# A graph kernel in which u is made by two products of 256 columns instead of three of 128, and added up by ACT and DVE

### Which function is being tuned?

```python
# block 0: eight Euler steps on the graph, then layernorm
h = einsum('bnd,ed->bne', x, fc_in_w) + fc_in_b
for _ in range(8):
    ax = einsum('nm,bmd->bnd', adj, h)
    f = sigmoid(alpha)[:, None] * 0.5 * (ax - h) + h @ w_eff - h + x
    h = h + f / 8
x1 = layernorm(x + h)
# block 1: attention over edges, softmax among edges of one src, then layernorm
Xq, Xv = x1 @ W_lin.T, x1 @ W_val.T
e = sum(leaky_relu(Xq[src] + Xq[dst]) * a) + log(adj[src, dst] + 1e-8)
attn = softmax of e over the edges with the same src
Y = segment_sum(attn * Xv[dst], src)
out = layernorm(x1 + Y @ W_out.T)
```

### Which lines change?

W_out's high and low parts now stand side by side in one tile, so that one product of 256 columns holds both. In the loop, u takes two such products (of the high and of the low part of the sums) for each batch, into the four banks `yps`, each batch with two halves of 128 columns. ACT copies the first halves (`u_half`), and DVE adds the second (`u_copied`). The low x low product is now part of the sum. The adds stand in DVE's list behind `s_split` of tiles 2 and 3. The tail keeps the old form of u.

```diff
-        wh, wl = sb("wh", [P, 3, D], F32R), sb("wl", [P, 3, D], F32R)
+        w2 = sb("w2", [P, 3, 2, D], F32R)
+        wh, wl = w2[:, :, 0, :], w2[:, :, 1, :]
...
+        def u_halves(t):
+            return yps[:, 2 * t:2 * t + 2, :].rearrange("p k (b h e) -> p (k b) h e", b=2, h=2)
...
             def u_copy(cc, t):
                 act.wait_ge(u2_ready, ET * cc + t + 1)
-                act.activation(usum[:, t, :], att[t][:, :], ACT.Copy).then_inc(u_copied, 1)
+                act.activation(usum[:, t, :].rearrange("p (b e) -> p b e", b=CB), u_halves(t)[:, :, 0, :], ACT.Copy).then_inc(u_half, 1)
...
+            def u_wide(cc, t):
+
+                es = slice(t * P, (t + 1) * P)
+                for b in range(CB):
+                    if t == 0:
+                        pe.wait_ge(av_lo, 2 * cc + b // 2 + 1)
+                    mm = accumulate(yps[:, 2 * t + b // 2, (b % 2) * 2 * D:(b % 2 + 1) * 2 * D],
+                                    [(v[:, b, es], w2[:, 2, :, :].rearrange("p h e -> p (h e)")) for v in (avh, avl)])
+                mm.then_inc(u2_ready, 1)
...
                     if c == 1:
                         pe.wait_ge(bias_copied, 1)
-                    else:
-                        pe.wait_ge(u_copied, ET * (c - 2) + 1)
                     turn_x(c, 0)
...
                 if attend:
-                    u_tile(c - 1, 0)
-                    u_tile(c - 1, 1)
+                    u_wide(c - 1, 0)
+                    u_wide(c - 1, 1)
                 s_tile(c, 3)
...
                 for t in range(NT):
                     out_tile(cc, t)
 
+                pe.wait_ge(u_copied, ET * cc)
                 for t in range(NT):
                     pe.wait_ge(x1_last, t + 1)
...
-                pe.wait_ge(u_copied, ET * cc)
                 lin(cc, 0, gh, gl, att)
...
+            def u_sum(cc, t):
+                dve.wait_ge(u_half, ET * cc + t + 1)
+                rows = usum[:, t, :].rearrange("p (b e) -> p b e", b=CB)
+                dve.tensor_tensor(rows, u_halves(t)[:, :, 1, :], rows, ALU.add).then_inc(u_copied, 1)
...
                 s_add(c, 2)
                 s_split(c, 2)
+                if attend:
+                    u_sum(c - 1, 0)
                 s_add(c, 3)
                 s_split(c, 3)
+                if attend:
+                    u_sum(c - 1, 1)
```

More of the change, by code:

```diff
@@ L244, in graph_kernel @@
         bias_copied = sem("bias_copied")
-        u_copied, u_stored = sem("u_copied"), sem("u_stored")
+        u_half, u_copied, u_stored = sem("u_half"), sem("u_copied"), sem("u_stored")
         zero_stored, nodes_ready = sem("zero_stored"), sem("nodes_ready")
@@ L633, in body @@
                     act.wait_ge(w_turned, 2)
-                    act.activation(wh[:, :, :].rearrange("p i e -> p (i e)"), att[0][:, 0:3 * D], ACT.Copy).then_inc(w_hi, 1)
+                    act.activation(wh, att[0][:, 0:3 * D].rearrange("p (i e) -> p i e", i=3), ACT.Copy).then_inc(w_hi, 1)
                 y_copy(c, 0, 0)
@@ L1133, in edge_index @@
                 dve.wait_ge(w_hi, 1)
-                dve.tensor_tensor(wl[:, :, :].rearrange("p i e -> p (i e)"), att[0][:, 0:3 * D],
-                                  wh[:, :, :].rearrange("p i e -> p (i e)").bitcast(F32), ALU.subtract)
+                dve.tensor_tensor(wl, att[0][:, 0:3 * D].rearrange("p (i e) -> p i e", i=3), wh.bitcast(F32), ALU.subtract)
                 link(dve.tensor_copy(sorted_c, att[0][:, 3 * D:3 * D + 2 * ET].rearrange("p (t s) -> p t s", t=ET)))
```

### Where does the old version spend its time?

One profiled execution on the slowest core, in us unless ns is written; L12 is line 12 of the kernel. 1 busy time (PEld: TensorE's weight loads), 2 busy tenths in 40 slices (PEclk: granted clock), 3 DMA queues, 4 the chain that ended last, 5 costly groups with the idle time before them and its releaser, 6 DMA issues.

```text
span 404.3 us, 5441 instructions
## 1 busy us (share of the span) xinstructions
PE 386.0 (95%) x1970; PEld 332.9 (82%) x1970; DVE 248.2 (61%) x723; ACT 146.5 (36%) x317; POOL 115.2 (28%) x138
## 2 busy tenths in 40 slices
PE   4999999999999999999999999999999999998990
PEld 3778899899888998988889989888899898875680
DVE  6888846355586343855566538555664375578866
ACT  3321322331206233223062672231627722245453
POOL 2501040030024500131656302226564001273214
PEclk9999999999999999999999999999999999999996
DMA  8200000300002400601443105114431130151015
GB/s 223 43 2 0 0 2 0 107 0 2 0 0 83 126 3 0 208 2 52 79 116 120 52 28 165 69 54 78 127 109 52 47 111 2 52 78 28 2 52 156
DMA packets 26943, 24.54 MB, mean 61 GB/s; under 512 B 2978, under 2 KB 20260, under 8 KB 26916
## 3 DMA queue, kind: packets, MB, share of 16 engines
q1 hardware_dynamic: 23348, 17.90, 14.2%
q0 software_dynamic: 2752, 6.29, 7.5%
q10 hardware_dynamic: 816, 0.00, 0.1%
HBM read 15.28 MB, written 8.91 MB: 60 GB/s over the span
## 4 chain that ended last, share of the span: by engine, by line
PE 90%; DVE 5%; ACT 2%; POOL 1%; DMA 1%; issue 0%; SPq 0%; DVEq 0%
PE yps L720 25%; PE left L788 22%; PE left L810 20%; PE att L720 7%; PE yps L753 5%; PE att L776 2%; PE yps L1035 1%; PE att L817 1%; PE att L840 1%; PE yps L732 1%; DMA r<-in_adj_dram 1%; POOL rstd L492 1%; DVE st L1285 1%; DVE xraw L1322 1%; DVE sl L1248 1%; DVE y L1244 1%
## 5 line engine op out<-in xcount | busy, mean ns | idle before, releaser
L720 PE MATMUL yps<-rh,kth 128*128 128x384 f32 x192 | 65.0, 339 | 0.0
L720 PE MATMUL yps<-rh,ktl 128*128 128x384 f32 x192 | 64.2, 335 | 0.0
L720 PE MATMUL yps<-rl,kth 128*128 128x384 f32 x192 | 64.2, 334 | 0.0
L1227 DVE TENSOR_TENSOR ktl<-left,kth 128x512 fp32r<-128x512 f32 x32 | 22.0, 689 | 39.4 <-ACT kth L541 39.4
L1235 DVE TENSOR_TENSOR y2l<-yps,y2h 128x256 fp32r<-128x256 f32 x32 | 13.6, 424 | 51.8 <-ACT y L565 51.5
L564 ACT ACTIVATE y2h<-yps 128x256 fp32r<-128x256 f32 x32 | 12.3, 386 | 75.3 <-PE yps L720 75.3
L720 PEld LDWEIGHTS yps<-rh,kth 128*128 128x128 f32 x192 | 36.1, 188 | 0.5 <-issue 0.2
L397 POOL CAST xh<-xraw 128x512 fp32r<-128x512 f32 x15 | 9.7, 644 | 94.2 <-DVE attn L1361 53.8
L720 PEld LDWEIGHTS yps<-rl,kth 128*128 128x128 f32 x192 | 36.1, 188 | 0.3
L720 PEld LDWEIGHTS yps<-rh,ktl 128*128 128x128 f32 x192 | 36.0, 188 | 0.0
L549 ACT ACTIVATE y<-y,shift,rstd 128x128 f32<-128x128 f32 x48 | 19.5, 482 | 33.0 <-POOL shift L413 25.9
(11 more groups left out here) (296 smaller groups left out, 908.1 us busy)
## 6 DMA issues: line engine op xcount, KB each, us to landing
xraw<-in_x_dram SPq DMA_DIRECT2D x16, 256.0 KB, 4.2
x_rows<-y SPq DMA_DIRECT2D x12, 256.0 KB, 2.0
r<-x_rows SPq DMA_DIRECT2D x3, 1024.0 KB, 5.5
out_dram<-r SPq DMA_DIRECT2D x12, 256.0 KB, 2.3
u_rows_d<-tv SPq DMA_DIRECT2D x6, 256.0 KB, 2.1
r<-in_adj_dram SPq DMA_DIRECT2D x4, 256.0 KB, 4.0
out_dram<-xraw SPq DMA_DIRECT2D x4, 256.0 KB, 2.6
r<-u_rows_d,small POOLq DMA_INDIRECT x12, 5.2
```

Source lines behind the costliest of these rows:

```text
L720: mm = pe.matmul(out_ap, l, r, start=(i == 0), stop=(i == len(todo) - 1))
L1227: dve.tensor_tensor(ktl[:, b % 2, j, :], left[(j - 1) % 2][:, :], kth[:, b % 2, j, :].bitcast(F32), ALU.subtract).then_inc(left_free, 1)
```

### What were the times without the change?

| what | us |
|---|---|
| time, median of 3 (lowest to highest) | 406.71 (406.02 to 408.22) |
| time of the profiled execution | 406.08 |
| its span | 404.3 |
| PE busy | 386.0 (95%) |
| DVE busy | 248.2 (61%) |
| ACT busy | 146.5 (36%) |
| POOL busy | 115.2 (28%) |

### What was expected?

TensorE, busy for 95% of the span, was taken to bound the kernel. 406.7 - 2.1 (products) + 4.0 (tail) + 1.2 (loop) = 409.8, taken as 409.3 us for possible overlap of waits, range 405.6 to 411.0.

### What happened to the run time?

Change in run time: +1.1%.

The changed kernel is slower: 410.83 us (410.41 to 411.49, 4 runs) against 406.37 us (405.96 to 408.22, 4 runs) of the kernel before. The ratio is 1.0108, with a 95% interval of 0.0025 to either side (1.0084 to 1.0133).

A forecast was written before the change was run, and what follows sets the result against it.

The forecast's parts named there:

- The 0.5 us taken off the sum: Whole kernel: some of the waits may overlap, so 409.3 us was taken instead of the sum 409.8.
- Saving of the products: u's products on TensorE: sixteen of 256 columns take 1.9 us, where 24 took 2.63; saves 0.7 in each of three rounds.
- The tail: Tail: u complete 4.8 us later; POOL, idle only 0.78 before the root, brings root and normalised tiles about 4.0 late.
- The loop: Loop: root 2.3 us late, bank free near 289.2, TensorE's third group due 288.5; stalls 0.6 us in two rounds.
- DVE and POOL have slack that makes up the lateness: Tail: slack makes up the gathers' lateness, only TensorE's saving stays, 404.6 us; no chance of its own given.
- DVE's extra 1.4 us in each round: Rival 1 in an experiment: DVE's added work behind the splits of s holds up the layernorm; stays at 410.8 us.

### Why was the prediction right, and where its terms were off?

The forecast was slower, 409.3 us; it came to 410.83. The main cause of the outcome is that u reaches DRAM later. Its last add stands in DVE's list behind a split of s, so u was whole at 192.4 us in the first round instead of 188.2. POOL's gathers of z need u, and POOL takes them ahead of the roots for x1's layernorm. With everything of the change kept but the store no longer waiting for the add (so that it stored only the first halves), the kernel took 403.90 us, 6.9 less; with nothing of the change but the later store, it took 414.22 against 406.34.

The steps were right in kind. The sum of the sizes was not quite: by the profiled executions the products saved 2.5 us (forecast 2.1), and the lateness cost 3.38 in the tail (forecast 4.0) and 4.27 in the loop (forecast 1.2). The 0.5 us taken off the sum because waits might overlap had nothing to show for it, and 410.83 is close to the upper end of the stated range, 411.0.

- **Saving of the products**, forecast 0.7 us in each of three rounds from the measured spacing of narrower and wider products: right. 24 products in 2.63 us became 16 in 1.91; with the wait taken away the rounds were 0.81, 0.79 and 0.91 us shorter than before, 2.5 in all for a forecast 2.1. TensorE: Matmul & The Clock Gate in the Trainium skill (Back-to-back issue gap) gives 262 cycles at 2.4 GHz for a single product of 256 columns, an estimate of 0.109 us; the trace has 0.12 between the starts, a little more. The other 0.1 us in each round lies in the twelve products behind u's, 2.76 us instead of 2.85 in the first round.
- **The tail**, forecast 4.0 us: right in kind, a little large, 3.38. The first gather started at 359.07. Before it was at 352.46. TensorE itself came some 2.2 us late there (2.93 at u's first product, less what the products saved), which makes it 354.7: the gather was 4.4 us late and not 4.8. DVE's wait for the first root grew from 0.21 to 3.96 us. With the roots put ahead of the gathers and u as late as ever, the tail was 57.90 us instead of 61.01, which shows that it is the order in POOL's list through which the lateness acts there.
- **The loop**, forecast 0.6 us in each of two rounds: this step was mis-sized. It measured 2.97 and 1.30 us. First, the forecast followed only the first of the two banks. TensorE's wait for it was 2.00 us in the first round and 0.44 in the second, and behind it came a wait for the second bank, 0.46 and 0.36 us: the roots of tiles 2 and 3 are late by the same list, and ACT's copy of the second bank stands behind the normalising that waits for them. (Idle times are counted from the end of a product's record, 0.39 us after its start, but products stand 0.23 apart. From start to start the two waits cost 2.16 and 0.61 us in the first round and 0.60 and 0.52 in the second, and the first product behind each wait takes 0.07 more: 2.9 and 1.3 us together.) Second, the first round was worse than the second, and the forecast took them as equal: from u's last add to the first gather it was 4.4 us there (192.4 to 196.8), against 3.2 before and 2.8 in the second round. What held up that one store was not settled; in the kernel before with only its store made late it was 4.0.
- **"DVE and POOL have slack that makes up the lateness"**, named as the strongest way to the other side: POOL had the slack that the idle times said, 2.4 us in the loop and 0.78 in the tail, and it was used up. TensorE's saving takes from it as well: with the wide products and a store that doesn't wait, POOL idled only 1.55 and 1.54 us ahead of the root in the loop and not at all in the tail. In the first round x1's statistics let the root start 0.9 us earlier (198.23 instead of 199.13), and the first gather came only 0.1 earlier (191.30 instead of 191.41). The slack sets how much lateness is free: with both of DVE's adds for u ahead of the fourth add of s, u was whole at 189.1 us, both loop rounds lost nothing, and the kernel took 403.72 us.
- **DVE's extra 1.4 us in each round** was left out of the sum, and rightly: with the adds kept in place and the store not waiting for them, nothing was lost.

### What carries over to other kernels?

A result that moves from one engine's list to another's comes when that list reaches it, not when the work is short: look at what the new list has ahead of it, and at who stores the result and gathers it next. On an engine that works in order, the idle time just before the instruction behind the gather is the lateness that is free, less what the same change takes off the work that this instruction waits for; what exceeds it goes into everything queued behind, also into work that needs none of the data. Follow such a delay to each buffer that it touches and not only to the first: where two banks alternate, both come late.

### What did the runs show of the hardware?

- DVE's four normalising instructions (SBUF to SBUF, 128x128 fp32 each) took 3.45 us beside a gather, a cast and a subtraction of POOL and 1.10 us away from them, 703 to 1443 ns each instead of some 340. The slowest, 1.44 us from 212.85, stood beside the subtraction (212.93 to 214.21) and not beside a gather. SBUF — State Buffer in the Trainium skill (SBUF: two separate sides) has VectorE in its two-port modes and GpSimd share a pair of ports: whichever starts first holds it for its whole instruction, and the other waits. The trace agrees in that DVE was held up; that the port was the cause was not tested.
- TensorE's granted clock fell after its long waits. In the tail of the changed kernel it waited 3.5 us, and the windows of its profile (stretch, its length, PE busy, granted clock, DMA share, GB/s) then show:

```profile
359.00:369.00 10.00, 6.46 (x29) 1.00 0.48 79
369.00:373.00 4.00, 4.00 (x12) 0.57 0.00 0
373.00:376.00 3.00, 3.00 (x14) 1.00 0.00 0
```

  A clock near 0.5 is the lower of the two levels, 1.2 GHz, and products of 512 columns stand 0.43 us apart there instead of 0.23. In the changed kernel most of that was hidden: the result was copied 0.92 us after DVE's last split, 0.83 before. In the kernel before with only its store made late it cost 0.9 us. With POOL's roots put ahead of its gathers, TensorE waited 4.87 us in the loop, and from 314.4 to 318.0 us, right behind that wait, the granted clock was 0.50. TensorE's waits in the loop of the changed kernel, at most 2.0 us, were followed by no such spacing.
